# A graph layer on one core: work dealt anew over the turns of the edge loop, and its offsets read without a check

## The diff under test

The offsets of a turn are still loaded by one instruction, but its eight values are no longer checked at run time (before, each was). Ranking 1 is advanced at slots 0, 3, ..., 18 (before 0, 2, ..., 12), and ranking 2 at 70, 72, ..., 82 (before 28, 32, ..., 52). The units of group 1 lie in slots 20 to 68 (before 14 to 64), those of group 2 in 84 to 144 (before 67 to 133). Beats: none in slots 0 to 19, 40 up to slot 128, 109 from there to slot 228, more than one in some slots; before, 35 up to slot 54, 52 up to 138 and 62 up to 212. In the first stage GpSimd clears the ring before it spreads the vectors; ScalarE takes the square root before it copies the biases; VectorE writes the owners of a group before it places the ranks; and TensorE takes up to three units of group 0 in each round of the token products from the sixth on, where it took one.

```diff
--- before.py
+++ after.py
@@ -48,18 +48,18 @@
 SLOTS = 4 * TURNS
 SORT_LOADS, UP_TURN = 6, 38
 RANK_STEPS = 7
-RANK_AT = [None, [2 * n for n in range(RANK_STEPS)], [28 + 4 * n for n in range(RANK_STEPS)]]
-BEATS = ((0, 0), (54, 35), (138, 87), (212, 149))
+FIRST_SLOT = [t // 2 for t in TILES0]
+RANK_AT = [None, [3 * n for n in range(RANK_STEPS)], [FIRST_SLOT[1] - 6 + 2 * n for n in range(RANK_STEPS)]]
+BEATS = ((0, 0), (20, 0), (128, 40), (228, 149))
 
 
 def unit_slots():
 
-    slots, first = {}, RANK_AT[1][-1] + 2
-    for n in range(UNITS[1]):
-        slots[first + n * 52 // UNITS[1]] = UNIT0[1] + n
-    second = max(slots) + 3
-    for n in range(UNITS[2]):
-        slots[second + 2 * n] = UNIT0[2] + n
+    slots = {}
+    for g in range(1, GROUPS):
+        first, last = RANK_AT[g][-1] + 2, FIRST_SLOT[g] - 6
+        for n in range(UNITS[g]):
+            slots[first + n * (last - first) // UNITS[g]] = UNIT0[g] + n
     return slots
 
 
@@ -75,8 +75,8 @@
     return BEATS[-1][1]
 
 
-def has_beat(s):
-    return beats_before(s + 1) > beats_before(s)
+def beats_at(s):
+    return range(beats_before(s), beats_before(s + 1))
 
 
 def gps_layer(nc, x, src, dst, edge_w, w_gnn, wx_t, w_qkv, ln1_g, ln1_b, bx, w_o, b_o, ln2_g, ln2_b,
@@ -433,12 +433,12 @@
                                base=HR - 1, pattern=[[HR, 4]], channel_multiplier=-1).then_inc(constants, 1)
 
 
+            pool.memset(acc[:, 0:sup0], 0.0).then_inc(acc_zeroed, 1)
             pool.wait_ge(fold_in, 16 * 6)
             for v in range(2):
                 for k in range(KC):
                     pool.tensor_copy(vbc[:, v, k, :], vecs[:, 1 + v, k:k + 1].to_broadcast([P, P])) \
                         .then_inc(vectors_spread, 1)
-            pool.memset(acc[:, 0:sup0], 0.0).then_inc(acc_zeroed, 1)
             pool.wait_ge(weights_in, 16 * 9)
             pool.tensor_scalar(bo8, bo8, 1.0 / HEADS, None, ALU.mult).then_inc(bo_scaled, 1)
 
@@ -571,6 +571,10 @@
                                              tinc.unsqueeze(1).to_broadcast([P, 2, K]), ALU.is_ge))
                 nc.vector.tensor_reduce(owner_col[:, :], owner_oh[:, :, :], X, ALU.add).then_inc(owner_columns, 1)
                 yield
+                dve.wait_ge(owner_rows, g + 1)
+                nc.vector.tensor_scalar(edge_owner[:, TILES0[g]:TILES0[g] + ROOMS[g]],
+                                        B[RANK_BANK][0:1, 2 * P:2 * P + ROOMS[g]], float(K - 1), float(C),
+                                        ALU.min, ALU.mult).then_inc(owners_known, 1)
                 for k in range(K):
                     nc.vector.scalar_tensor_tensor(cumv[:, k, :], cumv[:, k, :], d[:, k:k + 1], ohv[:, k, :],
                                                    ALU.add, ALU.mult).then_inc(rank_placed, 1)
@@ -584,10 +588,6 @@
                     link(nc.vector.tensor_tensor(cum[:, 0:n * T], cum[:, 0:n * T], cum[:, (left - n) * T:left * T],
                                                  ALU.add))
                     left -= n
-                dve.wait_ge(owner_rows, g + 1)
-                nc.vector.tensor_scalar(edge_owner[:, TILES0[g]:TILES0[g] + ROOMS[g]],
-                                        B[RANK_BANK][0:1, 2 * P:2 * P + ROOMS[g]], float(K - 1), float(C),
-                                        ALU.min, ALU.mult).then_inc(owners_known, 1)
                 yield
                 a, b, c = (oh_area[:, i * 2 * T:(i + 1) * 2 * T].bitcast(i32) for i in range(3))
                 link(nc.vector.tensor_copy(a, cum[:, 0:T]))
@@ -854,7 +854,8 @@
                     onehots(i + 1)
                 _, offsets = nc.values_load_multi_w_load_instructions(
                     edge_owner[0:1, i * HALF:(i + 1) * HALF], engines=[mybir.EngineType.DVE],
-                    min_val=0, max_val=(TT - 1) * C)
+                    min_val=0, max_val=(TT - 1) * C,
+                    skip_runtime_bounds_check_because="every owner is clamped to the last tile where it is computed")
                 for m in range(4):
                     s = 4 * i + m
                     dve.wait_ge(edge_products, 2 * s + 2)
@@ -869,7 +870,7 @@
                             advance(ranking[g])
                     if s in UNIT_AT or s in UNPACK_AT:
                         advance(sorting)
-                    if has_beat(s):
+                    for _ in beats_at(s):
                         advance(mixing)
             finished(sorting)
             finished(mixing)
@@ -1049,10 +1050,10 @@
                 for part, cols in ((wgx[:, m, C:QKV], slice(C, QKV)), (wfoldv[:, m, :], slice(0, C))):
                     nc.scalar.activation(part, B[m][:, cols], ACT.Identity, scale=vecs[:, 0, m:m + 1]) \
                         .then_inc(folded, 1)
+            square_root()
             act.wait_ge(bias_product, 1)
             for part, at in ((bqk[:, :], B[2][:, 0:QK]), (bv[:, :], B[3][:, 0:KC])):
                 nc.scalar.activation(part, at, ACT.Copy).then_inc(biases_copied, 1)
-            square_root()
 
 
             def xn_pair(r):
@@ -1184,7 +1185,7 @@
                             if i:
                                 act.wait_ge(edge_products, i * HALF)
                         scale_tiles(i + 1, m)
-                    if has_beat(4 * i + m):
+                    for _ in beats_at(4 * i + m):
                         advance(mixing)
             finished(mixing)
 
@@ -1354,8 +1355,9 @@
                         pe.wait_ge(owners_known, 1)
                     token_product(r - 1)
                     if r >= 5:
-                        sort_unit(done, 0)
-                        done += 1
+                        for u in range(done, min(done + 3, UNITS[0])):
+                            sort_unit(u, 0)
+                        done = min(done + 3, UNITS[0])
             for u in range(done, UNITS[0]):
                 sort_unit(u, 0)
 
```

## The program it belongs to

```python
xn = layernorm(x)                                     # x: 3125 x 256
support = xn @ gnn_weight
g = relu(segment_sum(support[dst] * edge_weight[:, None], src, 3125))   # 50000 edges
# mix: heads 8, DH 32, KR 4
h = layernorm(xn) * ln1_g + ln1_b;  xm = h @ Wx + bx, by heads
q = softmax(xm @ Wq, -1);  k = softmax(xm @ Wk, over nodes);  v = xm @ Wv
fx = concat(q @ (k^T v)) @ Wo + bo + xn
m = gelu(layernorm(fx; ln2) @ W1 + b1) @ W2 + b2 + fx  # MLP, 1024 wide
x1 = x + g + m
# 8 experts of width 682, top 2 of a softmax router
out = x1 + sum over the 2 experts of gate * (silu(z @ w1.T) * (z @ w3.T)) @ w2.T,  z = layernorm(x1)
```

## The kernel as it stood

| | |
|---|---|
| time, median of 3 runs | 1431.47 us (1430.27 to 1431.93) |
| the profiled execution | 1431.95 us, span 1430.1 us |
| TensorE (PE) busy | 1147.6 us, 80% |
| VectorE (DVE) busy | 741.3 us, 52% |
| ScalarE (ACT) busy | 366.4 us, 26% |
| GpSimd (POOL) busy | 686.4 us, 48% |
| mean granted clock of TensorE | 0.913 |

### Its profile

One profiled execution on the slowest core, in us unless ns is written; L12 is line 12 of the kernel. 1 busy time (PEld: TensorE's weight loads), 2 busy tenths in 40 slices (PEclk: granted clock), 3 DMA queues, 4 the chain that ended last, 5 costly groups with the idle time before them and its releaser, 6 DMA issues.

```text
span 1430.1 us, 19985 instructions
## 1 busy us (share of the span) xinstructions
PE 1147.6 (80%) x5833; PEld 868.8 (61%) x5834; DVE 741.3 (52%) x1583; ACT 366.4 (26%) x954; POOL 686.4 (48%) x721
## 2 busy tenths in 40 slices
PE   3786548655587898788999876469999999999994
PEld 2565337544455666566766654257777777777773
DVE  8678785678866767675445345652222222222221
ACT  2521021111223242233343232602121221212120
POOL 5000876454455777676777772033333333433331
PEclk8899678877799999999999897779999999999997
DMA  6020232211223332235444656421212121211213
GB/s 210 1 93 8 78 91 85 61 47 59 59 62 76 96 89 86 85 91 86 135 133 135 244 181 119 194 88 30 33 30 36 29 36 30 33 33 30 36 26 104
DMA packets 52124, 113.70 MB, mean 80 GB/s; under 512 B 10918, under 2 KB 33702, under 8 KB 51366
## 3 DMA queue, kind: packets, MB, share of 16 engines
q0 software_dynamic: 33024, 75.53, 22.6%
q1 hardware_dynamic: 19032, 37.34, 7.5%
HBM read 95.54 MB, written 20.50 MB: 81 GB/s over the span
## 4 chain that ended last, share of the span: by engine, by line
PE 64%; DVE 22%; issue 5%; DMA 3%; DVEq 2%; POOL 2%; SPq 1%; ACT 0%; POOLq 0%; ACTq 0%
PE bank L1583 18%; PE bank L1605 10%; PE bank L1499 10%; PE bank L1292 6%; DVE W2R L865 5%; PE bank L1453 5%; PE bank L1464 5%; DVE R L613 5%; PE bank L1592 3%; DMA W2R<-support_scratch,shared 2%; PE bank L1342 2%; POOL W2R L457 2%; DVE R L608 2%; DVE R L610 2%; DVEq L855 2%
## 5 line engine op out<-in xcount | busy, mean ns | idle before, releaser
L457 POOL DMA_INDIRECT W2R<-support_scratch,shared x464 | 492.0, 1060 | 352.9 <-issue 125.8
L865 DVE TENSOR_TENSOR W2R<-bank,W2R 128x256 f32 x464 | 196.4, 423 | 267.7 <-PE bank L1499 181.3
L1499 PE MATMUL bank<-W2R,shared 128*128 128x256 f32 x928 | 265.4, 423 | 52.3 <-DMA W2R<-support_scratch,shared 22.9
L1583 PE MATMUL bank<-R,WM 128*128 x896 | 277.5, 452 | 0.3 <-issue 0.3
L1499 PEld LDWEIGHTS bank<-W2R,shared 128*128 128x128 f32 x928 | 189.4, 212 | 114.2 <-issue 42.3
L1172 ACT ACTIVATE shared<-shared 128x128 f32<-128x128 bf16 x464 | 146.5, 389 | 436.8 <-DVE shared L716 436.8
L1292 PE MATMUL bank<-R 128*128 128x152 bf16 (+1 forms) x1568 | 139.6, 243 | 106.7 <-DVE R L613 106.1
L1583 PEld LDWEIGHTS bank<-R,WM 128*128 128x128 f32 x896 | 166.1, 190 | 70.7 <-issue 1.9
L1292 PEld LDWEIGHTS bank<-R 128*128 128x128 bf16 x1568 | 116.6, 103 | 143.8 <-DVE R L613 128.9
L996 DVE TENSOR_TENSOR WM<-WM,bank 128x342 f32<-128x342 f32 x112 | 57.2, 511 | 248.9 <-ACT WM L1236 248.9
L1605 PE MATMUL bank<-W2R,WM 114*128 x672 | 154.4, 379 | 0.8 <-DVE WM L1005 0.8
(11 more groups left out here) (253 smaller groups left out, 991.2 us busy)
## 6 DMA issues: line engine op xcount, KB each, us to landing
W2R<-support_scratch,shared POOLq DMA_INDIRECT x464, 2.8
W2R<-in_w_down SPq DMA_DIRECT2D x1, 5472.0 KB
R<-in_x SPq DMA_DIRECT2D x5, 640.0 KB, 8.8
support_scratch<-W2R SPq DMA_DIRECT2D x1, 3200.0 KB, 10.9
R<-in_w SPq DMA_DIRECT2D x2, 1600.0 KB, 10.9
sum_scratch<-M SPq DMA_DIRECT2D x5, 640.0 KB, 4.5
normalised_scratch<-M SPq DMA_DIRECT2D x1, 3200.0 KB, 15.6
out_rows_dram<-sum_scratch SPq DMA_DIRECT2D x1, 3125.0 KB, 12.0
```

Of the source, the lines that this page charges most:

```text
L457: pool.indirect_dma_start(gathered[:, n, :], None, support_d, bass.IndirectOffsetOnAxis(ap=tab_dst[:, col:col + 1].bitcast(u32), axis=0),) ...
L865: nc.vector.tensor_tensor(part, B[EDGE_BANKS[m % 2]][:, k * C:(k + 1) * C], part, ALU.add) \
L1499: mm(B[EDGE_BANKS[m % 2]][:, k * C:(k + 1) * C], S[:, i % 2 * HALF + 2 * m + k, :], gathered[:, i % RING * HALF + 2 * m + k, :], start=Tru ...
L1583: ins = mm(B[part][:, 0:HH], exT_ring[:, s, k, :], R1[:, ds(e * (KC * W13) + (k * W13 + part * HH), HH)], start=(k == 0), stop=(k == KC - 1))
```

## On the chip

Faster: a run takes 3.5% less time than it did.

The kernel takes 1380.93 us (median of 4 runs, 1379.66 to 1381.78), before 1431.31 us beside it: ratio 0.965, interval 0.964 to 0.967. The forecast was 1382.

The account below looks back on a forecast made before the run. Bounds in turn: VectorE's one-hots in the first stage, VectorE's queue in early slots, TensorE late. Minus 97 us by slot 128 (first stage's 20 included), plus 48 after, expert stage untouched: 1382 us, range 1352 to 1410.

Parts of the forecast that it names:

- First stage: Start of the kernel, VectorE's one-hots of group 0: owners at about 36, units without gap, gathers at about 118, minus 20 us.
- The checks: VectorE's queue in the gather turns: 464 checks of 183 + 23 ns, 96 us, would go.
- that lump: Slots 0 to 128: checks gone and ranking 2 moved clear of the units, priced together at 2.9 us a slot, 375 us.
- Slots 0 to 128: Early gather turns: slot 128 reached near 493 instead of about 590, minus 97 us including the first stage's 20.
- The bill: Slots from 128 on: 109 beats packed up to slot 228 load TensorE, 104 slots take about 340 us, not 292: plus 48.
- The end of the turns: End of the gathers, before the expert stage: near 833 us instead of 882.

## Looking back

### Why the time was right and its account was not

The time fell by 3.5% as forecast, to 1381 us. **The main cause is that the run-time checks of the eight offsets of a turn are gone.** With the checks alone put back the changed kernel took 1430.8 us, the time of before (ratio 1.001). With the checks alone taken out of the kernel before it took 1403.2, which is 27 us of the gain; the other 22 come from the new first stage and the new places of work, and only once the checks are gone. The checks cost so much because they stand in VectorE's own queue, between two adds: eight values at 0.275 us, 2.2 us a turn. VectorE stood idle for up to 2.6 us before an add, in the turn looked at for 2.42 us, the last 1.4 with its product ready. With the checks put back the last slot begins 51 us later, and 48 of these come in slots 0 to 128, where VectorE and TensorE hand the work back and forth. From 740 to 790 us TensorE is busy for 49.97 of 50 us either way, and the checks are hidden.

- **First stage (forecast: gathers 20 us earlier): mechanism right.** The owners came at 35.3 us instead of 47.6, the 7.9 us gap in front of VectorE's one-hots went, and the gathers began 17.5 us earlier. Of this only 1.4 us is an earlier first unit. The rest is waiting: the one-hots waited 2.7 us for TensorE instead of 18.5, in which the 7.9 is one wait and the others, of about 1.5 us each, fell as TensorE took up to three units in a round. The forecast had no gap at all and so ended the units near 113, where they ended at 116. With the old first stage alone put back the kernel took 12 us more: that an earlier start is kept to the last microsecond was too simple.
- **The checks (forecast as 96 us of VectorE's queue, with no gain of their own): this step failed.** They were summed by the durations of their two instructions, 206 ns a value, where the sequencer takes 275 with the gaps; and they were put into one number with the moved work. On their own they are worth 27 us in the kernel before and 50 in the changed one.
- **The new slots of rankings, units and beats: overrated by that lump.** With the old slots alone put back the kernel took 1389.2 us, so they are worth 8, and one of its four runs took 1381.3. They gain 44 us by slot 128 and give 37 back.
- **Slots 0 to 128 (forecast 97 us earlier, from 590 to 493): 85 measured by the adds.** Slot 128 began its adds at 626.7 us before and at 541.4 after. The 590 is where its first gather starts (592.1), and gathers run ahead of the adds by up to the 24 tiles of their ring. By the gathers it was 592.1 and 511.1, 81 us earlier. So 18 us of the miss at slot 128 are the estimate's (3.5 in the first stage, the rest because a slot took 3.0 us and not 2.9), and 30 are the lead of the gathers.
- **The bill (forecast: 340 us instead of 292 for the slots from 128 on, plus 48): its direction was right, its size and its mechanism only in part.** By the adds they took 290 us instead of 255, plus 35. The 292 was too long by the lead of the gathers. Of the 50 us by which the 340 was too long, the lead is 30, and the other 20 are the price of a slot, 340 / 104 = 3.3 us with its share of the ten units, where 290 / 103 = 2.8 were measured. The forecast made TensorE's beats alone the limit. TensorE was indeed full, but the gathers were too: they stood for 24.5 us until the table of group 2 was ready, whose sort now ends at slot 144 instead of 133, and the 160 from there on took 206.0 us, as they had before (205.5). With rankings and units alone at their old slots that wait went and the same slots took 272 us, yet the kernel took 1383.7, as slot 128 began 15.6 us later.
- **The end of the turns** came at 832 us, forecast 833. That is luck: the gain to slot 128 was forecast 12 us too large, and the bill behind it 13 us too large. The absolute places, too early by 48 us at slot 128 and too long by 50 behind it, cancelled in the same way.

Not settled is why the checks cost 50 us in the changed kernel and 27 in the kernel before. Most of the difference lies in slots 84 to 128: there the checks cost 20 us in the changed kernel and 3 in the kernel before. There the adds of the kernel before waited 28.0 us for TensorE's products and 5.8 for "issue", and those of the changed kernel with the checks 20.4 and 15.5. That the new places of work leave fewer other waits there to hide a held-up queue fits this. TensorE's mean granted clock there was 1.00 in the kernel before and 0.84 in the changed kernel with the checks (0.92 without them). No run tells apart how much of the 20 us is the queue itself and how much the lower clock.

Nor does an even spread of the MLP's beats win the bill back: with 0.82 beats a slot from slot 84 on, the last 103 slots took 274 us instead of 290, slot 128 came 12.3 us later, and the total stayed at 1381.3. TensorE had room then, but the gathers stood for the table of group 2 until 612.6 us and then took 204 us for the last 160. Each of the two limits, taken away alone, leaves the other; an earlier table together with spread beats was not run.

### What to carry to other kernels

Look at the sequencer rows of the engine that closes the loop: work that is not counted as busy (checks, register operations) lengthens the chain where it stands between two of its links, here with 0.275 us a value from start to start where the durations add up to 0.206. Price each part of a change by itself, by undoing it, before crediting a lump; here a one-line part carried 27 us of 50 by itself, and without it the rest of the change gained nothing. Moving background work between stretches pays only where the receiving stretch has room on every engine and queue, and where nothing downstream waits for the moved work, as the gathers did for the table of group 2. Progress is to be read from the consumer's instructions, not from a producer that runs ahead in a ring.

### Of the hardware

A checked register value cost 183 + 23 ns of VectorE's sequencer, 275 ns from one to the next. Back to back, 160 gathers of 128 rows took 203 to 206 us in the kernels where they had hardly a wait, 1.28 to 1.30 us each.

GpSimd's gathers stretch beside some of VectorE's adds. Timeline of the changed kernel:

```profile
396.74 4.32 DVE L588 TENSOR_TENSOR R<-R 128x1632 f32<-128x1632 f32 x5
...
397.06 2.35 POOL L457 DMA_INDIRECT W2R<-support_scratch,shared  x1 [0.30 <-issue]
...
399.72 1.35 POOL L457 DMA_INDIRECT W2R<-support_scratch,shared  x1 [0.30 <-issue]
401.19 0.98 DVE L866 TENSOR_TENSOR W2R<-bank,W2R 128x256 f32 x2
401.38 0.95 POOL L457 DMA_INDIRECT W2R<-support_scratch,shared  x1 [0.30 <-issue]
```

The gather instruction takes 2.35 us beside the fp32 adds of line 588, whose two inputs lie in SBUF, and 0.95 beside the adds of line 866, which have one input in PSUM (`bank`) and one in SBUF. The Trainium skill, "SBUF — State Buffer", section "Who interferes with whom", says that a VectorE instruction with two SBUF inputs contends with a GpSimd instruction that reads SBUF; this trace agrees with 2.35 us against 0.95, as the gather has an input in SBUF, its row numbers (`shared`), though no run here separates that read from the rest of the instruction.
